# The nine-row product of a graph layer: factors from PSUM by ScalarE, matmul rows in groups, maxima behind the additions

### What does this kernel compute?

```python
x = _layernorm(x + relation(x, adj))            # batches 8, nodes 1024, features 128
x = _layernorm(x + attention(x, adj))
x = _layernorm(x + chebyshev(x, adj, adj))
x = _layernorm(x + conv(x, adj, adj))

def relation(inputs, relation, g_w, g_b, weight, bias):     # the layer that the change touches
    w_j, w_i, w_r = g_w[:d], g_w[d:2 * d], g_w[2 * d]
    sj = inputs @ w_j
    si = inputs @ w_i
    res = si[:, :, None] + sj[:, None, :] + relation[None] * w_r + g_b
    agg = jnp.einsum('bij,bjd->bid', res, inputs)
    return agg @ weight + bias

def attention(x, a, w, a_src, a_dst):
    h = x @ w
    e = leaky_relu((h @ a_src)[:, :, None] + (h @ a_dst)[:, None, :], 0.2)
    alpha = softmax(where(a > 0, e, -inf), axis=-1)
    return einsum('bij,bjo->bio', alpha, h)
...
```

### What was edited?

The values of w_i are no longer copied to `s_ij` and then arranged by three VectorE operations for a whole pair. ScalarE writes them to two places of `fac_nr` straight from PSUM, once per group of blocks and before it makes the high part, and VectorE writes the difference behind each low part. The sums of inputs go to `lhs_rows` by one ScalarE operation for each batch. `factors` goes. TensorE's order is new: pair 0 takes the rows 0 to 3 and then two at a time, the adj transposes likewise; the later pairs put one row between `weighted_inputs` and `other_factor`, make `turn_factors` behind the second row, and finish rows 5 and 6 together. VectorE takes the maxima 6 (and 7, in the last pair) behind the first five additions. `norm0(p, 0)` stands behind `copy_heads` and `copy_x` on ScalarE.

```diff
@@ -106,7 +106,7 @@
         w2 = sb("w2", [P, 3, D])
         w3_plain, w3_r = twice("w3", 4 * D)
         w3 = w3_plain[:].rearrange("p (k d) -> p k d", k=4)
-        s_ij = sb("s_ij", [P, NB, S, 2])
+        s_j = sb("s_j", [P, NB, S, 1])
         x_sum = sb("x_sum", [P, S, 2])
         row_plain, row_r = twice("row", S * D)
         y_t = row_plain[:].rearrange("p (s d) -> p s d", s=S)
@@ -282,16 +282,19 @@
             unit_v(0, (s,))
         for ib in range(4):
             unit_at(ib)
-        for ib in range(NB):
+        for ib in range(4):
             unit("d", "row", 0, ib)
-            if ib == 2:
-                unit("a", "wt")
-            if ib == 3:
-                unit("a", "wsd")
-            if 2 <= ib < 6:
-                unit_at(ib + 2)
-            if ib == 5:
-                unit_x(1, 0)
+        unit("a", "wt")
+        unit_at(4)
+        unit_at(5)
+        unit("d", "row", 0, 4)
+        unit("d", "row", 0, 5)
+        unit("a", "wsd")
+        unit_at(6)
+        unit_at(7)
+        unit_x(1, 0)
+        unit("d", "row", 0, 6)
+        unit("d", "row", 0, 7)
         unit_x(1, 1)
         for p in range(1, PAIRS):
             unit_v(p)
@@ -299,7 +302,7 @@
                 unit("a", "dst", S * p - S - 1)
             for ib in range(NB):
                 unit("d", "row", p, ib)
-                if ib == 5:
+                if ib == 4:
                     if p == PAIRS - 1:
                         unit("a", "shift", 1)
                     unit_turn(p - 1, 0)
@@ -395,7 +398,6 @@
         prepared = sem("prepared")
         flagged = sem("flagged")
         bias_made = sem("bias_made")
-        fac_made = sem("fac_made")
         fac_turned = sem("fac_turned")
         fac_done = sem("fac_done")
         lhs_begun = sem("lhs_begun")
@@ -632,7 +634,7 @@
 
             def turn_factors(p):
 
-                pe.wait_ge(fac_made, p + 1)
+                pe.wait_ge(freed["d"], order[place["v", p, S - 1, 2]])
                 if p > 0:
                     pe.wait_ge(fac_done, p)
                 for g in range(3):
@@ -864,43 +866,49 @@
             turn_factors(0)
             relation_hop(0, 1)
             weighted_inputs(0)
+            relation_hop(0, 2)
             other_factor(0)
-            relation_hop(0, 2)
-            for ib in range(3):
+            relation_hop(0, 3)
+            for ib in range(4):
                 rank_one(0, ib)
             pe.wait_ge(att_in, 48)
             ready(nc.tensor.transpose(ring[:, bank("wt"), 0:P], w1[:, 0:D], ident[:]), "wt")
             transposes_adj(4)
-            for ib in range(3, NB):
-                relation_hop(0, ib)
-                rank_one(0, ib)
-                if ib == 3:
-                    pe.wait_ge(wt_done, 1)
-                    ready(nc.tensor.matmul(ring[:, bank("wsd"), 0:2], att_w_t, a_sd[:], start=True, stop=True), "wsd")
-                if ib < 6:
-                    transposes_adj(ib + 2)
-                if ib == 5:
-                    transposes_x(1, 0)
+            transposes_adj(5)
+            relation_hop(0, 4)
+            relation_hop(0, 5)
+            rank_one(0, 4)
+            rank_one(0, 5)
+            pe.wait_ge(wt_done, 1)
+            ready(nc.tensor.matmul(ring[:, bank("wsd"), 0:2], att_w_t, a_sd[:], start=True, stop=True), "wsd")
+            transposes_adj(6)
+            transposes_adj(7)
+            transposes_x(1, 0)
+            relation_hop(0, 6)
+            relation_hop(0, 7)
+            rank_one(0, 6)
+            rank_one(0, 7)
             transposes_x(1, 1)
             for p in range(1, PAIRS):
                 values(p)
                 if p > 1:
                     turn_dst(S * p - S - 1)
-                for ib in range(4):
-                    relation_hop(p, ib)
-                    if ib == 1:
-                        turn_factors(p)
+                relation_hop(p, 0)
+                relation_hop(p, 1)
+                turn_factors(p)
+                relation_hop(p, 2)
                 weighted_inputs(p)
+                relation_hop(p, 3)
                 other_factor(p)
                 relation_hop(p, 4)
                 for ib in range(5):
                     rank_one(p, ib)
-                relation_hop(p, 5)
-                rank_one(p, 5)
                 if p == PAIRS - 1:
                     turn_shift(1)
                 turn(p - 1, 0)
+                relation_hop(p, 5)
                 relation_hop(p, 6)
+                rank_one(p, 5)
                 rank_one(p, 6)
                 if p == 1:
                     pe.wait_ge(wsd_done, 1)
@@ -985,19 +993,30 @@
             def copy_x(p, s):
                 if p == 1 and s == 0:
                     act.wait_ge(mask_made, NB // 2 + 2)
-                if p > 0 and s == 0:
-                    act.wait_ge(lhs_begun, p)
                 for half in range(2):
                     u = place["x", p, s, half]
                     act.wait_ge(unit_ready, u + 1)
                     nc.scalar.activation(x_t0(p)[:, s, half * HALF:(half + 1) * HALF], ring[:, u % RING, :], ACT.Copy,
                                          accum_out=x_sum[:, s, half:half + 1]).then_inc(freed["a"], 1)
+                act.wait_ge(freed["a"], order[place["x", p, s, 1]])
+                if p > 0:
+                    act.wait_ge(sum_ready, p)
+                else:
+                    act.wait_ge(prepared, 1)
+                nc.scalar.activation(lhs_rows[:, s, :, :, s], x_sum[:, s, 0:1].unsqueeze(1).broadcast_to([P, 3, 3]),
+                                     ACT.Identity, bias=x_sum[:, s, 1:2]).then_inc(lhs_begun, 1)
 
             def value_high(p, batches=range(S)):
+                if p > 0:
+                    act.wait_ge(fac_turned, p)
+                else:
+                    act.wait_ge(prepared, 1)
                 for s in batches:
                     for g, (b0, n) in enumerate(GROUPS):
                         u = place["v", p, s, g]
                         act.wait_ge(unit_ready, u + 1)
+                        nc.scalar.activation(fac_nr[:, b0:b0 + n, s:s + 7:6],
+                                             v_view(u % RING, n)[:, :, D:D + 1].broadcast_to([P, n, 2]), ACT.Copy)
                         nc.scalar.activation(v_hi[:, b0:b0 + n, s, :], v_view(u % RING, n)[:, :, 0:D], ACT.Copy,
                                              scale=w_r[:, 0:1]).then_inc(v_hi_done, 1)
 
@@ -1178,7 +1197,7 @@
                     nc.scalar.activation(att_w_t, ring[:, u % RING, 0:P], ACT.Copy).then_inc(freed["a"], 1)
                     act.wait_ge(freed["a"], order[u])
                     act.sem_inc(wt_done, 1)
-                if ib == 4:
+                if ib == 5:
                     copy_small(w1[:, D:D + 2], 2, "wsd")
                     act.wait_ge(freed["a"], order[place["wsd",]])
                     act.sem_inc(wsd_done, 1)
@@ -1197,10 +1216,10 @@
                     block_high(0)
                     copy_shift(1)
                 copy_turn(p - 1, 0)
-                norm0(p, 0)
                 copy_heads(p - 1, 0)
                 if p + 1 < PAIRS:
                     copy_x(p + 1, 0)
+                norm0(p, 0)
                 copy_dst(S * p - S)
                 copy_turn(p - 1, 1)
                 if p + 1 < PAIRS:
@@ -1308,7 +1327,9 @@
                         nc.vector.scalar_tensor_tensor(
                             out=v_lo[:, b0:b0 + n, s, :], in0=src[:, :, 0:D], scalar=w_r[:, 0:1],
                             in1=v_hi[:, b0:b0 + n, s, :].bitcast(F32), op0=ALU.mult, op1=ALU.subtract)
-                        nc.vector.tensor_copy(s_ij[:, b0:b0 + n, s, :], src[:, :, D:D + 2]).then_inc(freed["d"], 1)
+                        nc.vector.tensor_copy(s_j[:, b0:b0 + n, s, :], src[:, :, D + 1:D + 2])
+                        nc.vector.tensor_tensor(fac_nr[:, b0:b0 + n, 3 + s:4 + s], src[:, :, D:D + 1],
+                                                fac_n[:, b0:b0 + n, s:s + 1], ALU.subtract).then_inc(freed["d"], 1)
 
             def mask_plain(n):
                 dve.wait_ge(adj_in[n], 16)
@@ -1325,29 +1346,10 @@
                 nc.vector.tensor_scalar(mask_t[:, jb, :], at_hi[:, jb, :].bitcast(F32), 0.0, None,
                                         ALU.is_le).then_inc(mask_t_made, 1)
 
-            def factors(p):
-
-                s_i = s_ij[:, :, :, 0]
-                dve.wait_ge(freed["d"], order[place["v", p, S - 1, 2]])
-                if p == 0:
-                    dve.wait_ge(prepared, 1)
-                else:
-                    dve.wait_ge(fac_turned, p)
-                link(nc.vector.tensor_copy(fac_nr[:, :, 0:2], s_i))
-                nc.vector.tensor_tensor(fac_nr[:, :, 3:5], s_i, fac_n[:, :, 0:2], ALU.subtract)
-                nc.vector.tensor_copy(fac_nr[:, :, 6:8], fac_n[:, :, 0:2]).then_inc(fac_made, 1)
-                dve.wait_ge(freed["a"], order[place["x", p, S - 1, 1]])
-                if p > 0:
-                    dve.wait_ge(sum_ready, p)
```

(45 more changed lines are left out.)

### What does the profiler show before the change?

How to read it: one execution, slowest core, us unless ns; L and a number is a source line. 1 busy time by engine, 2 the same in 40 slices (tenths; PEclk the granted TensorE clock), 3 DMA queues, 4 the chain that set the end, 5 groups by cost and what they waited for, 6 DMA issues and landing times.

```text
span 864.4 us, 14752 instructions
## 1 busy us (share of the span) xinstructions
PE 840.1 (97%) x5983; PEld 781.5 (90%) x5983; DVE 567.1 (66%) x1390; ACT 290.2 (34%) x601; POOL 186.6 (22%) x247
## 2 busy tenths in 40 slices
PE   7999999899999999999999999999999999999996
PEld 6999988889888889999999999999988888888885
DVE  4578599988999976787687768651533344335555
ACT  4252625254252342525442544342123233210000
POOL 5145426141242530231023102210110000002222
PEclk9999999999999999999999999999999999999999
DMA  7532323055676796100210000000940000490123
GB/s 265 134 113 99 147 98 148 26 203 187 207 258 220 245 314 176 49 25 2 74 50 25 2 1 2 22 2 1 270 121 0 1 1 1 121 250 19 31 68 97
DMA packets 80563, 88.08 MB, mean 102 GB/s; under 512 B 3728, under 2 KB 68304, under 8 KB 79472
## 3 DMA queue, kind: packets, MB, share of 16 engines
q1 hardware_dynamic: 70144, 53.32, 20.9%
q0 software_dynamic: 9632, 33.69, 11.1%
q10 hardware_dynamic: 720, 0.13, 0.1%
HBM read 54.53 MB, written 32.60 MB: 101 GB/s over the span
## 4 chain that ended last, share of the span: by engine, by line
PE 70%; DVE 21%; ACT 4%; issue 2%; DMA 1%; POOL 0%; POOLq 0%; DVEq 0%; SPq 0%; ACTq 0%
PE ring L777 16%; PE ring L801 10%; PE ring L838 9%; PE att L726 9%; PE ring L675 9%; DVE r_plain L1412 4%; DVE r_plain L1415 4%; DVE unwanted_plain L1393 3%; PE ring L746 3%; PE ring L740 3%; PE ring L824 2%; PE ring L813 2%; PE ring L702 1%; DVE xq L1428 1%; ACT r_plain L1074 1%
## 5 line engine op out<-in xcount | busy, mean ns | idle before, releaser
L777 PE MATMUL ring<-r,at_hi 128*128 128x256 f32 x1024 | 191.4, 287 | 0.0
L777 PEld LDWEIGHTS ring<-r,at_hi 128*128 128x128 f32 x1024 | 158.4, 191 | 0.0
L777 PE MATMUL ring<-r,at_lo 128*128 128x256 f32 x512 | 144.5, 282 | 0.0
L726 PE MATMUL att<-h_ext_plain,r_plain 128*128 128x129 f32 x1024 | 122.5, 276 | 3.1 <-ACT r_plain L1074 2.8
L726 PEld LDWEIGHTS att<-h_ext_plain,r_plain 128*128 128x128 f32 x1024 | 118.3, 192 | 5.0 <-ACT r_plain L1074 4.6
L1074 ACT ACTIVATE r_plain<-r_plain,e_d 128x1024 f32<-128x1024 f32 x64 | 73.4, 1150 | 100.7 <-DVE r_plain L1415 100.7
L675 PE MATMUL ring<-r,at_hi 128*128 128x256 f32 x512 | 97.7, 292 | 5.0 <-DVE xq L1368 3.5
L777 PEld LDWEIGHTS ring<-r,at_lo 128*128 128x128 f32 x512 | 97.5, 190 | 0.0
L1713 POOL TENSOR_TENSOR neg_m<-mv,minus_t 128x8 f32<-128x8 f32 x24 | 13.3, 554 | 353.9 <-DVE mv L1442 171.8
L675 PEld LDWEIGHTS ring<-r,at_hi 128*128 128x128 f32 x512 | 81.6, 196 | 6.6 <-DVE xq L1368 4.2
L1393 DVE CUSTOM_DVE_ANT_0 unwanted_plain<-r_plain 128x1024 bf16<-128x1024 bf16 x64 | 84.4, 1319 | 1.2
(11 more groups left out here) (167 smaller groups left out, 1442.8 us busy)
## 6 DMA issues: line engine op xcount, KB each, us to landing
r_plain<-shift_row SPq DMA_DIRECT2D x8, 1024.0 KB, 5.2
plain_kept<-r POOLq DMA_DIRECT2D x16, 512.0 KB, 4.8
square_kept<-r POOLq DMA_DIRECT2D x32, 256.0 KB, 4.2
r_plain<-in_adj_dram SPq DMA_DIRECT2D x8, 512.0 KB, 9.0
transposed_kept<-at_hi POOLq DMA_DIRECT2D x8, 512.0 KB, 4.6
transposed_kept<-at_lo POOLq DMA_DIRECT2D x8, 512.0 KB, 5.0
r_plain<-dst_row SPq DMA_DIRECT2D x8, 512.0 KB, 4.5
r_plain<-in_adj_dram POOLq DMA_DIRECT2D x8, 512.0 KB, 5.6
```

Of the source, the lines that this page charges most:

```text
L726: last = nc.tensor.matmul(att[:, k0, k * (D + 1):(k + 1) * (D + 1)], pt(g)[:, (b0 + k) * P:(b0 + k + 1) * P], h_ext[:, b % S, jb, :], star ...
L777: nc.tensor.matmul(ring[:, b, 0:S * D], a[:, jb, ib * P:(ib + 1) * P], z(hop, lo)[:, jb, :], start=(jb == 0 and n == 0), stop=False)
```

### How long did it take before?

| | before |
|---|---|
| profiled execution | 866.22 us, span 864.4 us |
| median of three runs | 865.94 us (863.29 to 868.28) |
| PE busy | 840.1 us, 97% |
| DVE busy | 567.1 us, 66% |
| ACT busy | 290.2 us, 34% |
| POOL busy | 186.6 us, 22% |
| mean granted TensorE clock | 0.992 |

### What did the forecast say?

TensorE was taken to bound the first layer, so the change was worth the waits removed from its stream: 2.5 + 3 + 1 - 0.5 - 0.6 = 5.4 us, from 866 to about 860.5 us, range 855 to 866.5.

### Did it help?

New time over old: 1.0121, so slower.

The changed kernel took 876.37 us, the median of four runs (875.55 to 876.95), against 865.86 us for the kernel before (four runs, 863.29 to 868.28): slower, ratio 1.0121, 95% interval 1.0091 to 1.0151.

A forecast was written before the change was run, and what follows sets the result against it.

The forecast's parts named there:

- the term for the weighted sums: Pair 1: TensorE stands about 1.5 us at the weighted sums, wanted after three rows, less 1 us gained elsewhere: minus 0.5 us.
- 1 us gained at the other factor: Pair 1: TensorE loses a wait of 1 us at the other factor, in exchange for waiting at the weighted sums.
- the strongest way to the slow side: GpSimd's sums 2 us late in three pairs, values 1 us in four: 10 us against 6.5 gained, about 870 us; slower 0.08.
- Pair 0: 3.7 us of factor work leaves VectorE's queue before the adj transposes' bank; small operations added, about 0.2 us per group: 2.5 us gained.
- Pair 3: Two of three maxima go behind the additions: at most 2.4 us less waiting, perhaps 1.6 us of clock; counted 3 us gained.
- Pair 2: One maximum leaves its place before the additions and the norm stands behind the head copies; TensorE idles 1.0 us: 1 us gained.
- The later values: Values arriving later add about 0.2 us in each of three pairs: minus 0.6 us.
- That the gain would last: The square stage behind the first layer is TensorE's too, so the gain should last; no size given.

### Why was the prediction wrong?

I forecast about 860.5 us, 5.4 us less than before, from gains of 2.5 us in pair 0, 3 in pair 3 and 1 in pair 2, less 0.5 for TensorE waiting on GpSimd's sums in pair 1 and 0.6 for later values. The kernel took 876.37 us, 10.5 more.

**The main cause.** In pairs 1 to 3 TensorE reaches the matmuls on the weighted sums before GpSimd has them. It stood there 4.3, 3.3 and 1.4 us, 9.0 in all, and ran the next row of 24 matmuls in 5.01, 4.47 and 4.46 us instead of 2.87, because the clock fell: 5.3 us more. In pairs 1 and 2 alone that is 11.3 us of the 15.0 that these pairs lost. Two parts of the change make this together. One asks for the sums after three rows instead of four. The other takes the factor operations away from VectorE, which had held its masks and maxima back until GpSimd's multiplications were over; without them both engines work at once and hold each other up. GpSimd's work on the sums went from 9.6, 8.6 and 8.6 us to 12.3, 11.3 and 9.5 in pairs 1 to 3. Added to the waits of 1.54, 0.48 and 0.41 us that the earlier place makes in the kernel before, this gives 4.2, 3.2 and 1.3 us: the measured waits, to about 0.1. Shown from both sides: with the sums put back behind four rows the kernel took 866.27 us, 10.1 less; with TensorE's order left as changed and only VectorE's masks and maxima moved behind GpSimd's sums it took 866.75 us, 9.6 less. And the earlier sums alone, put into the kernel before, cost only 2.2 us (868.11).

**The step that failed** is the term for the weighted sums, minus 0.5 us. I counted a wait of 1.5 us in pair 1, set against 1 us gained at the other factor, and none in pairs 2 and 3. I took GpSimd's time from the kernel before as if it belonged to GpSimd. It belonged to an order of VectorE that the change itself removes: the two multiplications went from 3.81 to 7.76 us in pair 1. I also priced the wait at its length, with nothing for the clock behind it. For the kernel before with the sums alone moved, where VectorE's order is left alone, the length was right, 1.54 us in pair 1; the clock was not, for even behind this wait the next row took 4.45 us. The 1 us gained in exchange was too much too: TensorE's wait at the other factor of pair 1 was 0.48 us. I had named the late sums as the strongest way to the slow side, with sums 2 us late in each of three pairs, values 1 us late in each of four and 870 us, and gave slower 8 in 100. The late sums were the outcome, and larger; the values of pairs 1 to 3 came only about 0.3 us later each.

**Pair 0** was right in kind and too small: I counted 2.5 us, and TensorE reached the values of pair 1 at 51.56 us instead of 56.55, 5.0 us earlier. The 3.7 us of VectorE's factor operations left the chain, and TensorE's wait of 3.8 us at the adj transposes went whole: the operation added to each group, counted at 0.2 us, takes 0.18 us on ScalarE and 0.15 on VectorE and delayed nothing that shows. The rest is the clock, which I had priced in pair 3 and left out here. Before, it was granted at 1.2 GHz from 17.9 to 24.8 us, and the first row took 4.17 us; now it stays up, and that row takes 2.95. At the end of the first row TensorE is 5.7 us ahead, more than the 5.0 at the end of the pair, so the rows taken in groups behind it added nothing that shows. This is read from the two traces; none of it was tried alone.

**Pair 3**: I counted 3 us from the maxima moved behind the additions and the clock. TensorE's wait of 2.5 us for the additions falls to 0.6, and the row behind it takes 2.95 us instead of 4.44, so the mechanism was right. In the changed kernel this is covered by the wait at the sums (pair 3 took 44.5 us, before 43.6). With the sums put back the pair took 41.8 us, a gain of 1.8 where I counted 3.

**Pair 2**: I counted 1 us of gain, from one maximum and the norm moved. I missed that rows 5 and 6 were now finished together while VectorE still takes two maxima between their additions, so that TensorE waited 2.4 us for a bank at the transposes of the next inputs and ran the next row in 4.01 us instead of 3.04. With rows 5 and 6 apart again the kernel took 873.8 us, 2.6 less than as changed, and that wait was gone. Its four runs spread from 871.57 to 875.48, so the 2.6 is rough. With the sums put back as well it took 863.69 us beside 864.90 for the kernel before, where the sums alone gave 866.27 beside 865.95: the rows still count once the sums are put right. Together they gave back 11.4 us by the ratios to the kernel before (12.7 by the plain times); 10.5 and 2.7 separately.

**The later values** were counted at 0.2 us in each of three pairs. TensorE's waits for them in pairs 1 to 3 went from 1.4 to 2.4 us, 0.3 a pair.

**That the gain would last** held: from the squares to the end both kernels take 684 to 685 us, and the six variants 683.6 to 685.4.

What stays open: even with the sums and the rows put back most of the 5 us won in pair 0 is lost again, since pair 1 takes 43.1 us against 39.3 before. 1.5 us of it is the wait at the sums and about 1.5 us the row behind it (4.37 us), both from GpSimd being held up; 0.6 us is the longer wait for the values ahead of the first row (0.93 us, before 0.37); the last 0.2 to 0.3 us I did not separate. Keeping VectorE off GpSimd's sums there as well did not help: the kernel took 872.5 us, because the masks and maxima then stood ahead of the other factor and TensorE waited 8.0 us for that in three pairs. An order that avoids both was not tried. Nor was ScalarE's later norm, a part of the change, tried by itself.

### What carries over to other kernels?

Before you take work off an engine's queue, ask what starts earlier because of it and whom that meets: here less than 4 us of small operations kept VectorE's long passes off GpSimd's multiplications. A duration read on GpSimd next to VectorE work belongs to the order of both queues and not to the instruction (here 1.9 or 5.9 us for the same multiplication); compare it with a stretch in which VectorE is idle. And when a consumer is moved earlier, price the wait with the row that may follow it at the low clock, not by its length alone, and price a wait that you remove the same way.

### What did the runs show of the hardware?

- GpSimd and VectorE hold each other up by whole instructions. A GpSimd multiplication of 128x1024 took 1.9 us beside an idle VectorE and up to 5.9 us when seven masks of VectorE (0.6 us each) ran through it: 4.0 us more, nearly the 4.3 us of the masks. The other way round, a VectorE operation on 128x16 elements took 1.80 us while GpSimd multiplied, where its neighbours took 0.2, and maxima of 1.2 us took up to 3.4. The Trainium skill, in "SBUF — State Buffer", section "Who interferes with whom", describes this: GpSimd shares a port pair with VectorE, and it meets VectorE operations with two SBUF inputs (when GpSimd reads SBUF too) and those in a two-port mode, of which it says "Whoever issues first gets the shared pair for the whole instruction; the other **fully blocks**". The traces agree as far as the durations go; which ports an instruction held they do not show. Beyond it, the 5.9 us show that several short VectorE instructions in a row can keep GpSimd out for the length of all of them: it was so with the masks in all four kernels that have this order. With the maxima of pair 2 the two engines took turns instead (multiplications of 2.96 and 2.88 us, maxima of 2.8 between them).
- The price of a wait of TensorE is not its length. Behind waits of 4.3, 3.3 and 1.4 us the next row took 1.6 to 2.1 us more, at the granted clock of 1.2 GHz for most of it. Behind waits of 0.5 us at the same place it kept 2.4 GHz. The length does not decide it alone: behind a wait of 2.45 us for a bank in pair 2 the next row took 4.01 us in the changed kernel, and behind the same wait of 2.44 us it took 3.04 with the sums put back, at 2.4 GHz throughout.
